# Mixing in four 64x64 tiles of TensorE and adding the low-rank product for four batches at once

**Trace summary.** The page is one execution under the profiler, slowest core; times in us unless marked ns, Lnnn a source line. Parts: engine busy times, 40 slices in busy tenths (PEclk is TensorE's granted clock), DMA queues, the critical chain, the costliest instruction groups (busy, mean ns, idle before and its releaser), DMA issues.

```text
span 47.9 us, 972 instructions; the slowest of 8 cores (45.1 to 47.9 us)
## 1 busy us (share of the span) xinstructions
PE 36.3 (76%) x308; PEld 18.0 (38%) x308; DVE 27.3 (57%) x71; ACT 28.8 (60%) x65; POOL 11.2 (23%) x18
## 2 busy tenths in 40 slices
PE   1999700630790299999999999979999999999600
PEld 1999600300770161591763263124225232234100
DVE  1884000020000899827997899999898998940400
ACT  3804430900044088450899999999999997457600
POOL 3205992000000005200007350520805309000000
PEclk9999997555555555559999999999999999999999
DMA  0498999997789999999329999398917328551992
GB/s 0 79 397 219 199 243 346 226 164 99 92 130 335 378 412 407 397 325 301 99 44 346 407 383 175 123 404 353 359 41 311 130 92 346 207 231 46 375 364 92
DMA packets 3750, 11.59 MB, mean 242 GB/s; under 512 B 450, under 2 KB 834, under 8 KB 3714
## 3 DMA queue, kind: packets, MB, share of 16 engines
q1 hardware_dynamic: 3714, 11.27, 75.1%
q10 hardware_dynamic: 32, 0.26, 3.0%
HBM read 7.34 MB, written 4.19 MB: 241 GB/s over the span
## 4 chain that ended last, share of the span: by engine, by line
PE 43%; DMA 27%; ACT 13%; issue 5%; SPq 3%; DVE 1%; DVEq 0%; ACTq 0%
DMA w_table<-w_rows 27%; PE ps_out L486 26%; PE ps_bx L453 7%; ACT x_odd L266 5%; PE ps_xt L437 4%; PE ps_sv L469 3%; ACT b_pair L256 3%; PE ps_sv L463 3%; ACT x_t L274 2%; ACT w_v L286 2%; ACT y L280 2%; SPq L179 2%; PE ps_xt L486 1%; SPq L191 1%; SPq L190 1%
## 5 line engine op out<-in xcount | busy, mean ns | idle before, releaser
L486 PE MATMUL ps_out<-x_odd,w_v 128*64 128x512 f32 (+2 forms) x32 | 17.2, 632 | 0.0
L486 PE MATMUL ps_out<-x_pair,w_v 128*64 128x512 f32 (+2 forms) x32 | 17.2, 632 | 0.0
L242 POOL MEMSET x_pair<- 64x1024 f32 x8 | 8.1, 1018 | 25.9 <-ACT x_odd L266 25.9
L280 ACT COPY y<-ps_out 128x512 f32<-128x512 f32 (+1 forms) x15 | 8.3, 573 | 3.0 <-PE ps_out L486 2.9
L266 ACT COPY x_odd<-x_pair 64x1024 f32<-64x1024 f32 x8 | 8.3, 1042 | 2.1 <-DMA x_pair<-x 2.0
L437 PE MATMUL ps_xt<-identity,x_pair 128*128 128x128 f32 x36 | 7.3, 344 | 2.3 <-DMA x_pair<-x 2.3
L392 DVE COPY x_odd<-a_table 16x512 f32 x14 | 8.2, 586 | 0.3
L437 PEld LDWEIGHTS ps_xt<-identity,x_pair 128*128 128x128 f32 x36 | 5.4, 180 | 5.4 <-DMA x_pair<-x 2.7
L274 ACT COPY x_t<-ps_xt 128x512 f32<-128x512 f32 x7 | 4.1, 583 | 5.3 <-PE ps_xt L437 4.7
L341 DVE TENSOR_TENSOR w_v<-w_table,identity 64x64 f32<-64x64 f32 x16 | 3.4, 213 | 5.3 <-DMA w_table<-w_rows 5.2
L453 PE MATMUL ps_bx<-x_t,b_pair 128*32 128x128 f32 x72 | 3.9, 342 | 3.1 <-ACT b_pair L256 3.1
(11 more groups left out here) (27 smaller groups left out, 23.1 us busy)
## 6 DMA issues: line engine op xcount, KB each, us to landing
x_pair<-x SPq DMA_DIRECT2D x8, 512.0 KB, 12.0
out<-y SPq DMA_DIRECT2D x5, 512.0 KB, 4.5
x_t_direct<-x_turned SPq DMA_DIRECT2D x3, 512.0 KB, 15.7
out<-y SPq DMA_DIRECT2D x4, 256.0 KB, 2.1
b_table<-b_cols SPq DMA_DIRECT2D x1, 512.0 KB, 6.6
w_table<-w_rows SPq DMA_DIRECT2D x1, 256.0 KB, 13.1
a_table<-a_rows SPq DMA_DIRECT2D x1, 256.0 KB, 13.4
a_table<-a_rows ACTq DMA_DIRECT2D x1, 256.0 KB, 12.0
```

The lines of the kernel that those rows point to most:

```text
L242: nc.gpsimd.memset(x_pair[spare[0], p % RING, :], 0.0).then_inc(spare_zeroed, 1)
L280: nc.scalar.copy(y[:, p, cols], bank).then_inc(y_copied, 1)
L486: last = nc.tensor.matmul(bank[x_rows[b]], w_v[:, p, b, :], tile(p, b)[:, cols], start=True, stop=True, tile_position=(0, x_rows[b].start))
```

**Timings so far.**

| | before |
|---|---|
| median of 3 runs | 50.79 us (50.04 to 51.23) |
| profiled execution, its own time | 49.66 us |
| its span on the slowest core | 47.9 us (cores 45.1 to 47.9) |
| TensorE busy | 36.3 us, 76% |
| VectorE / ScalarE / GpSimd busy | 27.3 / 28.8 / 11.2 us |
| bytes moved by the queues | 11.59 MB, mean 242 GB/s |

**Task.**

```python
# x (128, 64, 1024) f32: batch, channel, feature
# A (8 adapters, 1024, 16), B (8 adapters, 16, 1024), weights (16, 64, 64)
Bx = einsum('bni,bri->bnr', x, B[adapter_ids])
x  = x + einsum('bnr,bor->bno', Bx, A[adapter_ids])      # scaling is 1
W  = weights[mix_ids]
x  = x + einsum('bct,bcd->bdt', x, W)
```

**Patch.** The mix of a batch half becomes a product of its own with 64 contraction rows, placed by batch (row half) and by output half (column half). The low-rank product accumulates onto it, for four batches at once, in tiles of 32 contraction rows (rank, half) by 64 columns. For that V is written twice, each copy masked by the parity of its row, and A is kept as (rank, half) rows, picked by GpSimd. Folding Bx's four groups becomes a product with a fold matrix instead of a transpose and a reduction. No tile of x, x_t or y is used twice; four output banks serve one quad at a time. The eight stores of low halves go out from SyncE's queue, those of high halves from ScalarE's. One more half of a pair comes in turned (TURNED 9 to 8).

```diff
-        x_pair = sb("x_pair", [P, RING, T])
-        x_odd = sb("x_odd", [P, ODD_RING, T])
-        w_v = sb("w_v", [P, pairs, PAIR, C])
+        x_pair = sb("x_pair", [P, pairs, T])
+        w_mix = sb("w_mix", [P, pairs, C])
+        a_sel = sb("a_sel", [P, quads, BANK])
...
-        ps_out = psum("ps_out", [P, 2, H, BANK])
+        ps_out = psum("ps_out", [P, QUAD, BANK])
...
+        def store(eng, p, h):
+            to = out[PAIR * p:PAIR * (p + 1), :, h * BANK:(h + 1) * BANK].rearrange("b c t -> c b t")
+            return eng.dma_start(to, y[rows_of[h], PAIR * p:PAIR * (p + 1), :])
...
             load(0)
-            sp.dma_start(ids_raw[:], ids_rows).then_inc(ids_loaded, 16)
+            sp.dma_start(w_table[:], w_rows).then_inc(w_loaded, 16)
             sp.dma_start(b_table[:], b_cols).then_inc(b_loaded, 16)
             load(1)
-            sp.dma_start(w_table[:], w_rows).then_inc(w_loaded, 16)
-            sp.dma_start(a_table[a_half[1]], a_rows[:, 1]).then_inc(a_loaded[1], 16)
+            for home, cols in a_home:
+                sp.dma_start(a_table[home], a_rows[:, :, :, cols].rearrange("r h a t -> (r h) a t")
+                             ).then_inc(a_loaded, 16)
...
         @block.gpsimd
...
-                nc.gpsimd.memset(x_pair[spare[0], p % RING, :], 0.0).then_inc(spare_zeroed, 1)
+            pool.wait_ge(a_loaded, 16 * len(a_home))
+            for q in range(quads):
+                for j in range(QUAD):
+                    for home, cols in a_home:
+                        last = nc.gpsimd.tensor_copy(
+                            a_sel[quadrant[j], q, cols].rearrange("k (n t) -> k n t", n=1),
+                            a_table[home, bass.ds(adapter_of[QUAD * q + j], 1), :])
+                last.then_inc(a_picked, 1)
...
-                for b in range(PAIR):
-                    last = nc.tensor.matmul(bank[x_rows[b]], w_v[:, p, b, :], tile(p, b)[:, cols],
-                                            start=True, stop=True, tile_position=(0, x_rows[b].start))
-                last.then_inc(out_summed, 1)
...
+            def mix(p):
+                q, i = divmod(p, PAIR)
+                pe.wait_ge(x_loaded[p], 16)
                 pe.wait_ge(w_picked, p + 1)
+                if q >= 1:
+                    pe.wait_ge(y_by_act, PAIR * (q - 1) + i + 1)
+                    pe.wait_ge(y_by_dve, PAIR * (q - 1) + i + 1)
+                for h in range(H):
+                    for b in range(PAIR):
+                        nc.tensor.matmul(ps_out[rows_of[h], PAIR * i + b, :], w_mix[rows_of[b], p, :],
+                                         x_pair[rows_of[b], p, h * BANK:(h + 1) * BANK], start=True, stop=False,
+                                         tile_position=(rows_of[b].start, rows_of[h].start))
+
+            def add_low_rank(q):
+                pe.wait_ge(v_copied, q + 1)
+                pe.wait_ge(a_picked, q + 1)
+                for h in range(H):
+                    for j in range(QUAD):
+                        last = nc.tensor.matmul(ps_out[rows_of[h], j, :], v[quadrant[j], q, h, :],
+                                                a_sel[quadrant[j], q, :], start=False, stop=True,
+                                                tile_position=(quadrant[j].start, rows_of[h].start))
                 last.then_inc(out_summed, 1)
...
+            for q in range(1, quads):
+                mix(PAIR * q)
+                fold_bx(q)
+                mix(PAIR * q + 1)
+                make_v(q)
+                if q + 1 < quads:
+                    sum_bx(PAIR * (q + 1))
+                add_low_rank(q)
+                if q + 1 < quads:
+                    sum_bx(PAIR * (q + 1) + 1)
```

More of the change, by code:

```diff
@@ L29 @@
 GROUPS = 4
[L33 to L48, removed]
+QUAD = 4
+ROWS = P // QUAD
+IDLE = 31
+TURNED = 8
 def cond_resid_kernel(nc, x, x_turned, ids_rows, a_rows, b_cols, w_rows, out):
@@ L54, in cond_resid_kernel @@
     mixes = w_rows.shape[1]
-    pairs = batches // PAIR
+    pairs, quads = batches // PAIR, batches // QUAD
     K = T // P
@@ L58, in cond_resid_kernel @@
     BR = PAIR * R
[L59 to L69, removed]
+    KH = K // H
+    assert C == HALF and P // GROUPS == BR == ROWS == H * R and H == 2 and KH * P == BANK and TURNED % H == 0
+    turned_pairs = TURNED // H
+    rows_of = [slice(0, HALF), slice(HALF, P)]
+    quadrant = [slice(j * ROWS, (j + 1) * ROWS) for j in range(QUAD)]
+    PART = BANK // 2
+    a_home = [(quadrant[0], slice(0, PART)), (quadrant[2], slice(PART, BANK))]
     with ExitStack() as ctx:
@@ L98, in cond_resid_kernel @@
-        bx_t = sb("bx_t", [P, P])
-        bx = sb("bx", [P, BR])
-        y = sb("y", [P, pairs, T])
-        ps_xt = psum("ps_xt", [P, H, BANK])
-        ps_out = psum("ps_out", [P, 2, H, BANK])
-        ps_bx = psum("ps_bx", [P, BANK])
-        ps_sv = psum("ps_sv", [P, 2, P])
-        ps_s, ps_v = ps_sv[:, 0, :], ps_sv[:, 1, :]
+        a_sel = sb("a_sel", [P, quads, BANK])
+        bx_t = sb("bx_t", [P, quads, PAIR, P])
+        bx = sb("bx", [P, quads, PAIR, PAIR, ROWS])
+        v = sb("v", [P, quads, H, C])
@@ L108, in cond_resid_kernel @@
+        y = sb("y", [P, batches, BANK])
+        ps_xt = psum("ps_xt", [P, H, BANK])
+        ps_out = psum("ps_out", [P, QUAD, BANK])
+        ps_bx = psum("ps_bx", [P, PAIR * PAIR, P])
+        ps_sv = psum("ps_sv", [P, BANK])
+        ps_s = ps_sv[:, 0:P]
+        ps_v = ps_sv[:, P:P + C]
         ids_loaded = sem("ids_loaded")
+        ids_ready = sem("ids_ready")
         identity_zeroed = sem("identity_zeroed")
         identity_ready = sem("identity_ready")
-        b_loaded = sem("b_loaded")
@@ L112, in cond_resid_kernel @@
-        w_loaded = sem("w_loaded")
+        fold_ready = sem("fold_ready")
+        parity_ready = sem("parity_ready")
         idle_ready = sem("idle_ready")
[L114 to L124, removed]
+        a_loaded, b_loaded, w_loaded = sem("a_loaded"), sem("b_loaded"), sem("w_loaded")
+        x_loaded = [sem(f"x_loaded{p}") for p in range(pairs)]
+        xt_loaded = [sem(f"xt_loaded{p}") for p in range(turned_pairs, pairs)]
+        a_picked, b_picked, w_picked = sem("a_picked"), sem("b_picked"), sem("w_picked")
         xt_turned = [sem(f"xt_turned{h}") for h in range(H)]
@@ L128, in cond_resid_kernel @@
         bxt_copied = sem("bxt_copied")
-        bx_turned = sem("bx_turned")
-        bx_added = sem("bx_added")
+        bx_folded = sem("bx_folded")
+        bx_copied = sem("bx_copied")
         v_made = sem("v_made")
@@ L175, in load @@
             def load(p):
[L177 to L180, removed]
+                sp.dma_start(x_pair[:, p, :], x[PAIR * p:PAIR * (p + 1)].rearrange("b c t -> (b c) t")
+                             ).then_inc(x_loaded[p], 16)
             def load_turned(p):
-                banks = [H * p + h - TURNED for h in range(H) if not turned(p, h)]
@@ L185, in load_turned @@
-                if banks:
-                    at = slice(banks[0], banks[-1] + 1)
-                    sp.dma_start(x_t_direct[:, at], x_turned[:, at]).then_inc(xt_loaded[p], 16)
+                at = slice(H * (p - turned_pairs), H * (p - turned_pairs + 1))
+                sp.dma_start(x_t_direct[:, p - turned_pairs].rearrange("t (h n) c -> t h n c", h=H), x_turned[:, at]
+                             ).then_inc(xt_loaded[p - turned_pairs], 16)
             load(0)
-            sp.dma_start(ids_raw[:], ids_rows).then_inc(ids_loaded, 16)
+            sp.dma_start(w_table[:], w_rows).then_inc(w_loaded, 16)
@@ L197, in _ @@
+            for p in range(2, pairs):
+                if p >= turned_pairs:
+                    load_turned(p)
                 load(p)
             for p in range(pairs):
[L199 to L216, removed]
+                sp.wait_ge(y_by_act, p + 1)
@@ L218, in _ @@
+                sp.wait_ge(y_by_dve, p + 1)
+                store(sp, p, 0).then_inc(stored_low, 16)
+            sp.wait_ge(stored_low, 16 * pairs)
+            sp.wait_ge(stored_high, 16 * pairs)
         @block.gpsimd
@@ L258, in pick_b, with copy_xt, copy_y, store_high @@
                 last.then_inc(b_picked, 1)
[L260 to L284, removed]
-                for b in range(PAIR):
-                    last = nc.scalar.copy(w_v[a_at[b], p, b, :], ps_v[a_at[b], b * C:(b + 1) * C])
-                last.then_inc(v_copied, 1)
-            copy_odd(0)
+            def copy_xt(p):
+                act.wait_ge(xt_turned[0], p + 1)
+                nc.scalar.copy(x_t[:, p, 0:KH, :].rearrange("q k c -> q (k c)"), ps_xt[:, 0, :]
+                               ).then_inc(xt_copied[0], 1)
+            def copy_y(q, j):
+                act.wait_ge(out_summed, q + 1)
+                nc.scalar.copy(y[:, QUAD * q + j, :], ps_out[:, j, :]).then_inc(y_by_act, 1)
+            def store_high(p):
+                act.wait_ge(y_by_act, p + 1)
+                act.wait_ge(y_by_dve, p + 1)
+                store(act, p, 1).then_inc(stored_high, 16)
```

(242 more changed lines are left out.)

63 lines of the change are left out of this document (12 added, 51 removed).

**Predicted.** Before: table wait, TensorE-bound stretch, copy and store; after, queues end at 39 to 42 us, plus about 1.5 for landing. Span 42.2 plus 2.9 (median above span) gives 45.1 us, 8 in 10 between 42.5 and 49.0.

**Outcome.** New time over old: 0.945, so faster.

The changed kernel takes 47.90 us (median of 10, 47.12 to 50.13), the kernel before beside it 51.02 us (10, 50.04 to 52.59). The ratio is 0.945, with a 95% interval of 0.934 to 0.956: faster by 5.5%. The forecast was 45.1 us, about twice that gain. In some executions of each kernel the cores of one die show a lower clock and take longer: the medians here are over all executions, the ratio over the others alone (median of the changed kernel 47.7 us).

The account below looks back on a forecast made before the run.

Parts of the forecast that it names:

- Tables come in the same order, so the first stretch is hardly touched; the first low-rank product ends near 20 us: Up to about 16 us, awaiting tables: the change hardly touches this; a first low-rank product ends near 20 us.
- Four 64x64 tiles work at once: In the TensorE-bound stretch: if 64x64 tiles work at once, a quad mixes in 2.0 us; before, two mixes took 1.01 us.
- A quad costs 5.0 us instead of 6.2, three quads end near 35 us: TensorE-bound stretch: mixing 2.0, low rank 1.0, sums 1.1, folds and V about 0.9 us; three quads end near 35 us.
- small waits: In each quad: waits for the four output banks it holds, taken as small within its 5.0 us.
- So the queues take over and set the end at 39 to 42 us: After 16 us: remaining 8.6 MB take 22.6 us at 381 GB/s or 26 us at an assumed 330, ending at 39 to 42.
- About 1.5 us more for the last landing: At the kernel's end: the last landing adds about 1.5 us after the queues' end at 39 to 42 us.
- The strongest way to the other side: First quad: GpSimd picks A late, TensorE stays at 1.2 GHz, quads cost 7 us, time 52.5 us; slower by over 2%: 0.10.

**Why the gain was half of what the prediction had.**

**The main cause of the outcome** is that mixing no longer needs A and V, so that the mixes of the first two pairs run between their turns and sums while tables and x still land. On the slowest cores, pair 1 was complete at 27.7 us before and is at 20.0 after. With only these two mixes moved to just ahead of the first low-rank product, the kernel took 51.74 us instead of 47.90: 3.8 us lost, more than the 3.1 us that the change had gained. Pair 1 was then complete at 24.5 us, so 4.4 of the 7.6 us of lead hang on the early place of two mixes; no run takes the other 3.2 us apart.

**The gain stayed at half of the forecast** because computing ended at 38.2 us and not near 35, and because of the stores behind it: from the last bank copy to the end 6.7 us pass, against 2.5 us before, which gives 4.2 us of the lead back.

On the slowest core TensorE is at 2.4 GHz all through the early stretch, from 8 to 22 us, where it was at 1.2 GHz before. The level alone is not the gain. In the kernel before, two cores ran at 2.4 GHz all through this stretch and had pair 1 complete at 25.7 and 26.6 us, where the median of the eight cores is 26.1. In the changed kernel, two cores were at 0.57 of 2.4 GHz from 8 to 16 us, and their first low-rank product started at 18.9 and 19.1 us against 18.8 on the slowest. With products of zeros in the old places of the two late mixes the time was 49.99 us instead of 51.74; whether the 1.75 us come from the clock is not settled. With the mixes merely late, the one core that kept 2.4 GHz up to 22 us started its first low-rank product 1.7 us or more ahead of the other seven, which speaks for the clock; with the products of zeros, the five cores that kept it were not clearly ahead of the other three (19.5 to 21.6 us, against 21.3 to 22.5).

Point by point:

- *Tables come in the same order, so the first stretch is hardly touched; the first low-rank product ends near 20 us.* The time held: it ended at 20.0 us. What it was worth was overlooked. The prediction compared the price of a quad (four batches, two pairs) before and after, and never asked when pair 1 was complete before, which was 27.7 us. So it had the gain in the wrong stage. Loading w_table early in the kernel before, and nothing else, brought no gain (ratio 1.014).
- *Four 64x64 tiles work at once.* Right: the four products of a pair's mix, 512 columns each, take 1.02 us together, and the eight 32x64 ones of a quad 1.13 us. "TensorEngine Tiling (Array Packing)" of the Trainium skill, section Key Properties, says that different tiles can load weights and multiply in parallel; the trace agrees, with those numbers. A mix of both halves cost 2.02 us before, and TensorE's busy time fell by 5.3 us.
- *A quad costs 5.0 us instead of 6.2, three quads end near 35 us.* This term was mis-sized. They took 7.0, 5.7 and 5.4 us and ended at 38.2; six pairs took 18.1 us where the kernel before took 17.4. By the rows of the slowest core TensorE works 5.2 us for a quad in midstream: 2.1 of mixing, 1.13 of low-rank product, 1.1 of sums and 0.84 of folding and V, where the prediction had 2.0, 1.0, 1.1 and 0.9. The rest is the four output banks, held by one quad at a time, at which it had guessed "small waits": in the second and third quad TensorE stands idle for 0.61 and 0.37 us until a bank is copied, and in the third another 0.4 us until V is copied. The first of the three also carries the last turned pair: 1.29 us of two bank copies, 0.61 us of x_t and 0.43 us of sums before its first mix. The kernel before had also been faster than the price that the prediction gave it, 17.4 us for six pairs against 18.6 at 6.2 us a quad.
- *So the queues take over and set the end at 39 to 42 us.* This step failed. With each mix of the last six pairs computed twice, and not a byte more to move, the time rose from 47.90 to 53.46 us. The chain of TensorE and bank copies set the end of computing, and the queues had gaps: a DMA share of 0.85 between 30 and 38 us. Their rate at full busy share was 290 to 296 GB/s between 8 and 22 us and 350 from 22 to 30, where the prediction took 381 or an assumed 330.
- *About 1.5 us more for the last landing.* This term failed by 5 us, and is where the rest of the gain went: 6.7 us pass from the last bank copy (38.9) to the end (45.6), against 2.5 us before. A whole quad, 1 MB, is stored only after the last low-rank product; its first stores are issued at 38.95 us, the queues fill again only at 40.1, and they then move 254 GB/s. The kernel before stored its last pair in three parts while it still mixed. With the same stores reading 128 partitions the rate was 386 GB/s and the time 46.91 us, though on its slowest core a backlog of earlier stores kept the stretch at 7.1 us; with all stores from one queue, 48.07 us, no change. "SBUF — State Buffer" of the Trainium skill, section Can I just issue two DMAs to hit both halves?, says that two copies at partitions 0 and 64 gain only about 6% over one, and that all ports are reached only by one transfer across all 128 partitions; the trace agrees in so far as halves in two queues went at 254 GB/s and halves in turn from one queue at 243, while stores across 128 partitions went at 386; no run here stored one half alone, so the 6% itself is not shown.
- *The strongest way to the other side*, GpSimd picking A late and a clock of 1.2 GHz, did not come. GpSimd's first pick started at 13.7 us and TensorE never waited for it. But what drives that rival, an idle TensorE at 1.2 GHz, is seen where the first two mixes were late: the slowest core was busy for 4.29 us of the 8 from 8 to 16 us, and at 0.50 of 2.4 GHz.

That the span came within 3.4 us of the forecast (45.6 against 42.2 us) is in part luck. Had the three quads ended at 35 us, the 7.4 us that pass from the last low-rank product to the end would have given 42.4 us, an estimate from these rows, which is the forecast by another way than the queues.

What stays open: whether the slow stores come from the 64 partitions or from the order of their 2 KB rows in memory, which one run changed together; how the 3.8 us of the late mixes divide between the mixing and the clock; and what the 3.2 us of lead that late mixes left are made of.

**What to carry to other kernels.**

Ask of a change not only what a stage costs, but when each piece of output is complete before and after: work that is freed from a late input moves into a wait that is already paid for. When the batch of work per step grows, count its last step alone, the compute, the copy and then all its stores at the rate of that store's shape, as nothing overlaps them. And before handing the end to the queues, add up the chain with its buffer waits; here it was still the longer one.

**What the runs showed of the hardware.**

- **VectorE slowed beside GpSimd.** The changed kernel adds w_mix on VectorE (two inputs from SBUF) while GpSimd copies A. One such instruction takes 205 ns at best and 425 ns at worst. VectorE's rows of the changed kernel, two groups beside GpSimd's copies, then one after them (start us, us, instruction):

```profile
14.17 1.72 DVE L240 TENSOR_TENSOR w_mix<-w_table,identity 64x64 f32<-64x64 f32 x4
...
25.58 1.66 DVE L240 TENSOR_TENSOR w_mix<-w_table,identity 64x64 f32<-64x64 f32 x4
...
31.32 0.92 DVE L240 TENSOR_TENSOR w_mix<-w_table,identity 64x64 f32<-64x64 f32 x4
```

  GpSimd's copies run from 13.7 to 27.6 us and take 386 to 397 ns each, so they are not slowed to speak of. Both slow groups cost time on the path. The first lies in the chain of the slowest core: it holds up the copy of Bx, and TensorE idles 0.69 us before the first fold. The second holds up a bank copy (27.26 us, against a quad complete at 27.0), which ends at 27.95, and TensorE's next mix at 28.11 with it, by some 0.2 us. "SBUF — State Buffer" of the Trainium skill, section Who interferes with whom, says that a VectorE instruction with both inputs in SBUF contends with GpSimd's reads; the trace agrees, 1.66 us against 0.92 us for the same four instructions.
- **Issuing the stores.** A store with two 2 KB rows from each of 64 partitions keeps SyncE's sequencer for 595 ns, one with a single 2 KB row from each of 128 partitions for 332 ns, both 256 KB.
- **A busy share does not tell the clock.** With products of zeros in the places of the first two mixes, the granted clock from 8 to 16 us was 0.50 on one core and 1.00 on another, with TensorE busy for 6.84 and 6.77 us of the 8: 61 products on the one, 84 on the other.
